# A four-layer network on one core: two-round line attention and a transposed operand in the second triangle

### Which function is being tuned?

```python
x = x + L0(_gn(x))          # line attention
x = x + L1(_gn(x))          # Fourier operator
x = x + L2(_gn(x))          # triangle, einsum('bkjd,bkid->bijd')
x = x + L3(_gn(x))          # triangle, einsum('bikh,bjkh->bijh')

# L0
q, k, v1, v2 = (_linear(ef, W, b) for W, b in ...)
qk = jnp.einsum('bild,bljd->bilj', q, k) * scale
a = jax.nn.softmax(qk, axis=-1)
ctx = jnp.einsum('bilj,bljd->bild', a, v2) * v1
out = _linear(ctx, Wo, bo)

# L3
z = _layernorm(pair, ln_g, ln_b)
a = (z @ Wa.T + ba) * jax.nn.sigmoid(z @ Ga.T + bga)
b = (z @ Wb.T + bb) * jax.nn.sigmoid(z @ Gb.T + bgb)
g_o = jax.nn.sigmoid(z @ Wg.T + bg)
t = jnp.einsum('bikh,bjkh->bijh', a, b)
t = _layernorm(t, lnh_g, lnh_b)
out = (t @ Wo.T + bo) * g_o
```

### Which lines change?

In the attention, GpSimd copies rows and cols of g + 2 ahead of normalising g; TensorE projects k and q two groups ahead, as separate steps, and v1 and v2 one group ahead; the output and its eviction follow two groups behind; q and k get two buffers, v1 and v2 four. VectorE evicts group g - 2's output between the two maxima. In layer 3, X holds its operand with the two token axes exchanged: the projection writes it at a stride of 128 floats, the staged weights come from Y, and the moving operand is read from X contiguously. Layer 2 keeps its program. The diff, cut:

```diff
-        q_sb, k_sb = sb("q", [P, B, CH // 2]), sb("k", [P, B, CH // 2])
-        v1_sb = sb("v1", [P, 2, B, CH // 2])
-        v2_sb = sb("v2", [P, 2, ROWS, P])
+        q_sb, k_sb = sb("q", [P, 2, B, CH // 2]), sb("k", [P, 2, B, CH // 2])
+        v1_sb = sb("v1", [P, 4, B, CH // 2])
+        v2_sb = sb("v2", [P, 4, ROWS, P])
...
                 def iteration(g, four):
+                    if within(g, 2):
+                        stage_rows(g + 2, (four + 2) % 4)
+                        stage_cols(g + 2, (four + 2) % 4)
                     if within(g):
                         for h in range(2):
                             normalise(g, four % 2, h)
-                    if within(g, 2):
-                        stage(g + 2, (four + 2) % 4)
...
             def _(pe):
...
                 def iteration(g, four):
                     if within(g):
-                        scores(g)
+                        scores(g, four % 2)
+                    if within(g, -2):
+                        output(g - 2)
+                    if within(g, 1):
+                        project_v1(g + 1, (four + 1) % 4)
                     if within(g, -1):
                         turn(g - 1, (four + 1) % 2)
                     if within(g, 1):
-                        project_qk(g + 1, (four + 1) % 4)
+                        project_v2(g + 1, (four + 1) % 4)
+                    if within(g, 2):
+                        project_k(g + 2, (four + 2) % 4)
                     if within(g, -1):
-                        context(g - 1, (four + 1) % 2)
-                    if within(g, 1):
-                        project_v(g + 1, (four + 1) % 4)
-                    if within(g, -1):
-                        output(g - 1)
+                        context(g - 1, (four + 3) % 4)
+                    if within(g, 2):
+                        project_q(g + 2, (four + 2) % 4)
...
             def _(act):
...
                 def iteration(g, four):
+                    if within(g, 1):
+                        take_qk(g + 1, (four + 1) % 2)
+                    if within(g):
+                        exponentials(g, four % 2, 0)
                     if within(g, -1):
                         act.wait_ge(s.l0_turned, 2 * g - 1)
                         act.copy(probs_t[:, 0].rearrange("p r n -> p (r n)"), turned[0][:, :]).then_inc(s.l0_turned_sb, 1)
                     if within(g):
-                        for h in range(2):
-                            exponentials(g, four % 2, h)
+                        exponentials(g, four % 2, 1)
                     if within(g, 1):
-                        take_qk(g + 1)
-                        take_v2(g + 1, (four + 1) % 2)
+                        take_v2(g + 1, (four + 1) % 4)
...
             def _(dve):
...
                 def iteration(g, four):
+                    if within(g, -2):
+                        context(g - 2, (four + 2) % 4)
                     if within(g):
                         maximum(g, 0)
+                    if within(g, -2):
+                        output(g - 2, (four + 2) % 4)
+                    if within(g):
+                        maximum(g, 1)
                     if within(g, -1):
                         dve.wait_ge(s.l0_turned, 2 * g)
                         dve.tensor_copy(probs_t[:, 1].rearrange("p r n -> p (r n)"), turned[1][:, :]).then_inc(s.l0_turned_sb, 1)
                     if within(g):
-                        maximum(g, 1)
-                    if within(g, -1):
-                        context(g - 1, (four + 1) % 2)
-                    if within(g):
                         inverse(g, four % 2, 0)
                     if within(g, 1):
-                        take_v1(g + 1, (four + 1) % 2)
+                        take_v1(g + 1, (four + 1) % 4)
                     if within(g):
                         inverse(g, four % 2, 1)
-                    if within(g, -1):
-                        output(g - 1, (four + 3) % 4)
...
-        x_rows = m.X[:, :].rearrange("p (r n) -> p r n", r=N)
-        x_cols = m.X[:, :].rearrange("p (r n) -> p n r", r=N)
+        x = m.X[:, :].rearrange("p (r n) -> p r n", r=N) if first else m.X[:, :].rearrange("p (n r) -> p r n", r=N)
+        x_cols = m.X[:, :].rearrange("p (r n) -> p n r", r=N) if first else m.X[:, :].rearrange("p (n r) -> p n r", r=N)
+        held, moving = (x_cols, y_cols) if first else (y_cols, x_cols)
...
-                                for q, view in enumerate((x_rows, y)):
+                                for q, view in enumerate((x, y) if first else (y, x)):
...
-                            pool.tensor_copy(m_st[:, four], x_cols[:, ds(g * ROWS, ROWS), :]).then_inc(s.tt_stage[0], 1)
+                            pool.tensor_copy(m_st[:, four], held[:, ds(g * ROWS, ROWS), :]).then_inc(s.tt_stage[0], 1)
...
-                            dve.tensor_copy(m_st[:, four], x_cols[:, ds(g * ROWS, ROWS), :]).then_inc(s.tt_stage[1], 1)
+                            dve.tensor_copy(m_st[:, four], held[:, ds(g * ROWS, ROWS), :]).then_inc(s.tt_stage[1], 1)
...
-                                               flat(y_cols[:, ds(g * ROWS + j, 1), :]), start=True, stop=True)
+                                               flat(moving[:, ds(g * ROWS + j, 1), :]), start=True, stop=True)
```

More of the change, by code:

```diff
@@ L363, in line_attention @@
         step = m.step
-        s = parallel_sems(m, "l0_weights l0_bias l0_bias_sb l0_cols l0_rows l0_begun l0_proj_qk l0_proj_v1 l0_proj_v2 l0_qk l0_v1 l0_v2 "
+        s = parallel_sems(m, "l0_weights l0_bias l0_bias_sb l0_cols l0_rows l0_begun l0_proj_qk l0_proj_v2 l0_qk l0_v1 l0_v2 "
                           "l0_scores l0_top l0_neg l0_exp l0_inv l0_probs l0_turned l0_turned_sb l0_ctx l0_ctx_sb l0_out l0_done")
@@ L402, in run @@
         def run(eng, iteration):
-            iteration(0, 0)
+            for g in range(2):
+                iteration(g, g)
             with eng.Fori(0, NCH // 4 - 1) as g4:
                 for four in range(4):
-                    iteration(4 * g4 + 1 + four, (1 + four) % 4)
-            for g in range(NCH - 3, NCH + 1):
+                    iteration(4 * g4 + 2 + four, (2 + four) % 4)
+            for g in range(NCH - 2, NCH + 2):
                 iteration(g, g % 4)
@@ L418, in _, with stage_rows, stage_cols @@
                 pool.sem_inc(s.l0_begun, 1)
-                def stage(g, four, start=False):
-                    if not start:
+                def stage_rows(g, four):
+                    if not isinstance(g, int) or g >= 2:
                         pool.wait_ge(s.l0_proj_v2, g - 1)
                     pool.tensor_copy(rows[:, four % 2], m.X[:, ds(g * CH, CH)]).then_inc(s.l0_rows, 1)
+                def stage_cols(g, four):
                     if not isinstance(g, int) or g >= 4:
@@ L438, in iteration @@
                             normalise(g, four % 2, h)
-                    if within(g, 2):
-                        stage(g + 2, (four + 2) % 4)
                 for g in range(2):
-                    stage(g, g, True)
+                    stage_rows(g, g)
+                    stage_cols(g, g)
                 run(pool, iteration)
@@ L455, in project, with project_k, project_q, project_v1 @@
                     return mm
-                def project_qk(g, four, start=False):
+                def project_k(g, four):
                     pe.wait_ge(s.l0_rows, g + 1)
-                    pe.wait_ge(s.l0_cols, g + 1)
-                    if not start:
+                    if not isinstance(g, int) or g:
                         pe.wait_ge(s.l0_qk, g)
                     pe.sem_inc(s.l0_begun, 1)
[L463 to L467, removed]
+                    project(0, slice(2 * N, 4 * N), "k", rows[:, four % 2])
+                def project_q(g, four):
+                    pe.wait_ge(s.l0_cols, g + 1)
+                    pe.sem_inc(s.l0_begun, 1)
+                    project(0, slice(0, 2 * N), "q", cols[:, four]).then_inc(s.l0_proj_qk, 1)
+                def project_v1(g, four):
+                    if not isinstance(g, int) or g:
                         pe.wait_ge(s.l0_v1, g)
                         pe.wait_ge(s.l0_v2, g)
+                    pe.sem_inc(s.l0_begun, 1)
+                    project(2, slice(0, 2 * N), "v1", cols[:, four])
+                def project_v2(g, four):
                     for r in range(ROWS):
@@ L473, in project_v, with scores @@
                     mm.then_inc(s.l0_proj_v2, 1)
-                    project(2, slice(0, 2 * N), "v1", cols[:, four]).then_inc(s.l0_proj_v1, 1)
-                def scores(g):
+                def scores(g, par):
                     if not isinstance(g, int) or g:
@@ L482, in scores @@
                             b, half, at = unit(h, r)
-                            mm = pe.matmul(scored[h][:, r * N:(r + 1) * N], q_sb[half, b, at], k_sb[half, b, at], start=True, stop=True)
+                            mm = pe.matmul(scored[h][:, r * N:(r + 1) * N], q_sb[half, par, b, at], k_sb[half, par, b, at],
```

(48 more changed lines are left out.)

### What did one profiled run look like?

The page is one execution under the profiler, slowest core; times in us unless marked ns, Lnnn a source line. Parts: engine busy times, 40 slices in busy tenths (PEclk is TensorE's granted clock), DMA queues, the critical chain, the costliest instruction groups (busy, mean ns, idle before and its releaser), DMA issues. The chain is left out here.

```text
span 2402.1 us, 51519 instructions
## 1 busy us (share of the span) xinstructions
PE 1869.0 (78%) x14100; PEld 1415.6 (59%) x14100; DVE 1663.9 (69%) x4126; ACT 1559.9 (65%) x3843; POOL 594.5 (25%) x653
## 2 busy tenths in 40 slices
PE   3999638677777999999879698000978886789998
PEld 2666427677766999998557576000356632357843
DVE  5777787799966888886445477776677387357246
ACT  2777513377778888887757586853866554676566
POOL 1444332155520000000600000032256421136211
PEclk9999969799999999999989899555999998899999
DMA  4000100300000000000000011531312143222057
GB/s 158 1 0 0 47 8 0 126 15 0 0 1 0 2 0 0 0 0 1 0 1 0 18 69 54 140 96 51 127 70 83 35 140 106 107 79 92 9 176 244
DMA packets 65009, 123.37 MB, mean 51 GB/s; under 512 B 10672, under 2 KB 13744, under 8 KB 63280
## 3 DMA queue, kind: packets, MB, share of 16 engines
q1 hardware_dynamic: 60624, 121.51, 14.6%
q10 hardware_dynamic: 4320, 1.09, 0.2%
HBM read 63.85 MB, written 58.72 MB: 51 GB/s over the span
## 5 line engine op out<-in xcount | busy, mean ns | idle before, releaser
L1351 PE MATMUL bank<-l_pt,X 128*128 128x128 f32 x2176 | 265.0, 275 | 0.0
L1285 DVE SCALAR_TENSOR_TENSOR X<-X 128x256 f32<-128x256 f32 x544 | 227.1, 479 | 45.9 <-ACT X L1314 45.7
L1351 PEld LDWEIGHTS bank<-l_pt,X 128*128 128x128 f32 x2176 | 253.7, 192 | 0.0
L1314 ACT ACTIVATE X<-X 128x256 f32 (+1 forms) x544 | 231.9, 500 | 3.3 <-PEq L1166 3.3
L1464 ACT ACTIVATE l_q<-X,l_pt 128x128 f32 (+1 forms) x384 | 157.2, 482 | 32.3 <-POOL l_q L1718 20.9
L1101 PE MATMUL bank<-X,l_q 128*128 128x128 f32 x1280 | 158.1, 280 | 12.5 <-DVE l_q L1022 10.5
L1101 PEld LDWEIGHTS bank<-X,l_q 128*128 128x128 f32 x1280 | 149.6, 194 | 15.3 <-DVE l_q L1022 10.8
L1393 POOL TENSOR_TENSOR Y<-Y,X 128x512 f32 x32 | 40.0, 1269 | 467.2 <-ACT X L1428 467.2
L1022 DVE SCALAR_TENSOR_TENSOR l_q<-X,l_q 128x256 f32<-128x256 f32 x288 | 147.8, 575 | 3.3 <-ACT l_q L1127 3.3
L2096 PE MATMUL bank<-l_ws_parts,l_pj_high 64*128 64x256 f32 x1024 | 127.3, 309 | 27.3 <-POOL l_pj_low L2081 13.2
L1340 PE MATMUL bank<-c_eye,X 128*128 128x128 f32 x1088 | 142.9, 275 | 6.1 <-DVE X L1285 6.1
(11 more groups left out here) (303 smaller groups left out, 5239.6 us busy)
## 6 DMA issues: line engine op xcount, KB each, us to landing
chunks_kept<-l_nz_x SPq DMA_DIRECT2D x64, 256.0 KB, 2.0
gates_kept<-l_pj_g SPq DMA_DIRECT2D x64, 256.0 KB, 2.0
l_ot_x<-chunks_kept SPq DMA_DIRECT2D x64, 256.0 KB, 3.5
l_ot_g<-gates_kept SPq DMA_DIRECT2D x64, 256.0 KB, 3.9
X<-in_x SPq DMA_DIRECT2D x4, 2048.0 KB, 14.3
x_kept<-Y SPq DMA_DIRECT2D x8, 1024.0 KB, 12.0
chunks_kept<-l_q SPq DMA_DIRECT2D x32, 256.0 KB, 2.0
l_q<-chunks_kept SPq DMA_DIRECT2D x32, 256.0 KB, 2.7
```

Source lines behind the costliest of these rows:

```text
L1285: last = dve.scalar_tensor_tensor(out=values[:, g % 2, n, :], in0=t.xs_flat[:, ds(2 * p + 1, 1), :].rearrange("p a n -> p (a n)"), scalar= ...
L1314: ins = act.activation(values[:, g % 2, n, :], t.xs_flat[:, ds(2 * p, 1), :].rearrange("p a n -> p (a n)"), ACT.Identity, scale=t.v[:, ds( ...
L1351: mm = pe.matmul(m.ps[4 + 2 * par + b][:, 0:N], v_sb[:, g % 2, b, n * P:(n + 1) * P], t.pt[:, b, 4 * g + n, :], start=(g == 0 and n == 0), ...
```

### How fast was the old version?

| what | value |
|---|---|
| time, median of 3 runs | 2403.34 us (2401.88 to 2408.96) |
| the profiled execution's own time | 2403.96 us |
| its span | 2402.1 us |
| busy: PE, DVE, ACT, POOL | 1869.0, 1663.9, 1559.9, 594.5 us |
| attention, 100 to 140 us: PE, DVE, ACT, POOL busy | 37.54, 28.62, 30.60, 18.63 of 40 us, PEclk 1.00 |
| attention, scores of two rounds in a row | begin at 155.84 and 163.26 us |
| in that round, q and k projections, then context | begin at 158.52, 158.97 and 159.54 us |
| attention, output eviction (L607) | 1123 ns each |
| layer 3, contraction, 2240 to 2250 us | PE 10.00, ACT 5.72 of 10 us, PEclk 1.00 |
| layer 3, projection, two chunks in a row (L2096) | begin at 2152.63 and 2155.47 us |

### What was predicted before the run?

Line attention was taken as bound by TensorE, and layer 3's contraction as keeping TensorE busy with strided reads. The terms -9, -19 and +5.5 us sum to -22.5 us, so 2381 us, range 2368 to 2393.

### Did it help?

Run time went down by 0.94%.

The kernel now takes 2380.53 us, median of 4 runs (2379.5 to 2383.14), against 2404.76 us before (2401.88 to 2408.96, 4 runs). The ratio is 0.9906 with a 95% interval of 0.9891 to 0.992: about 23 us less, 19 to 26 us by the interval.

A forecast was written before the change was run, and what follows sets the result against it.

The forecast's parts named there:

- -9 us for the attention: Line attention: TensorE's 0.49 us wait at q goes, less 0.1 and 0.1 us, so 0.29 us times 32 rounds.
- -19 us for layer 3's contraction: Layer 3's contraction: reading the moving operand contiguously takes it from 56.5 us to 37.5 us.
- +5.5 us for layer 3's projection: Layer 3's projection: writing X transposed takes 371 instead of 285 ns a write, 2 x 0.086 x 32.
- 1.17 us a chunk for layer 3: Layer 3's contraction: TensorE at 1.11 us and eviction at 1.04 us on two banks make about 1.17 us, 37.5 us in all.
- two of the four products of half a chunk: Layer 3's projection: two of a half's four writes lie on the loop TensorE, sigmoid, product, TensorE; +5.5 us.
- The mis-sized term: Line attention: the second transpose waits for an output eviction of 1.1 us, which follows a maximum; 0.1 us allowed.
- 0.29 us had been expected: Line attention: gain per round, 0.49 us of wait less 0.1 us for a group's start and 0.1 us for the transpose.

### Why the time fell by the 23 us predicted, and which terms were off

The forecast was 2381 us, the measured time is 2380.53 us; its three terms were -9 us for the attention, -19 us for layer 3's contraction and +5.5 us for layer 3's projection. **The main cause is the contiguous moving operand of layer 3's contraction**: its matmuls fell from a mean of 397 to 299 ns and the contraction from 56.5 to 41.4 us, 15 us less, and with layer 3's part of the change alone the kernel was 12 to 13 us faster (2393.28 against 2405.4 us). The Trainium skill, page "SBUF — State Buffer", section "Door 1: The DMA port swizzle", says that each access which moves to another 16-byte line of SBUF pays a penalty, and that float32 can be strided for free only up to 4 elements. The trace agrees: at a stride of 128 floats the instructions lasted 397 ns, contiguous 299 ns.

- **Contraction, -19 us predicted, -15 us measured.** The forecast took layer 2's 35.4 us for 32 chunks, 1.11 us each, as TensorE's own time, and got 1.17 us a chunk for layer 3. This is the step that failed. TensorE's own chunk is 0.89 us: with four banks instead of two, and nothing else changed, eight chunks took 7.14 us, layer 3's contraction 31.8 us, layer 2's 30.2 us and the kernel 2366.97 us. On two banks a chunk starts only when the one two before it is evicted, and layer 3's took 1.245 us. Layer 2's 1.11 us was a mean of a steady 1.02 us, held by the banks as well, and of a start at a granted clock of 0.50. Layer 3's contraction also starts at that clock after 5.60 us of waiting. That made its first four chunks 1.6 us longer, and the forecast had no term of its own for it: 32 chunks of 1.245 us are 39.8 us, and with the 1.6 us the 41.4 us measured.
- **Projection, +5.5 us predicted, +2.8 us measured.** The forecast let two of the four products of half a chunk count in full. The strided write did rise as forecast, from 285 to 375 ns. But a chunk grew only from 2.84 to 2.95 us (2141.24 to 2144.19 us in the trace after), 0.11 instead of 0.17 us. The four products of a half start 0.19 to 0.22 us apart both before and after, though they last 0.28 to 0.38 us, so they overlap and the longer write counts fully only where it is the last. This reading comes from the rows; no run isolates it.
- **Attention, -9 us predicted, 5.8 to 9.5 us less measured by its last context (7.7 us by the means of two traces without and three with the change's attention), and 3 us of that not from what was described.** The forecast said that GpSimd's late copy of `cols` held the q projection. That was right: with GpSimd's two tasks exchanged in the kernel before, and nothing else, the 0.49 us wait vanished, the steady round fell from 7.42 to 7.08 us and the kernel from 2405.4 to 2397.18 us. The round of the change takes 7.26 us, not the 7.13 us forecast. The mis-sized term is the wait of the second half of the transposes for VectorE's output eviction: 0.1 us was allowed, 0.22 us of idle TensorE was measured. Moving the projection of k ahead of the transposes removed it and brought the round to 7.08 us, though 0.33 us of waiting for VectorE's copy of the turned probabilities came in its place. 0.16 us times some 29 steady rounds is 4.6 us, where 0.29 us had been expected. Not forecast at all were 3.1 us in the first rounds, where TensorE had waited 2.67 us for k and then ran at a lower granted clock (0.66 on average, 1.00 after).
- **The sum.** The stages give -8, -15 and +3, some -20 us, at the small end of the measured interval of 19 to 26 us. Another 3 us or so lie in the stretch between the attention and layer 2's contraction, whose instructions are the same: 1573.4 to 1576.3 us in four traces with the change's attention, 1576.9 to 1579.8 us in three without. Its cause stays open. So the half microsecond between forecast and result is luck: the contraction gave 4 us and the attention 1 us less than forecast, the attention's own gain came in part from elsewhere, the projection cost 3 us less, and a stretch that the forecast left out gave the rest. The parts measured alone, 10 us and 12 to 13 us less, add up to the whole within their intervals.

The attention's deeper order (k and q projected two groups ahead, the output two behind, more buffers) was not needed for its gain. Alone it took 2395.86 us (ratio 0.9958, 0.9942 to 0.9974), exchanging two calls on GpSimd 2397.18 us (0.9965, 0.9954 to 0.9977): no difference that these runs can tell. By its steady round the exchange was ahead, 7.08 against 7.26 us.

### What carries over to other kernels?

Before deepening a pipeline, see which single instruction ends the wait and whether its engine can simply do it earlier: one exchange of two calls did what more buffers and a new order on four engines did. The duration of a stage per chunk is not the engine's speed while producer and consumer alternate on two banks: add production, eviction and the two hand-overs, divide by the number of banks, and compare that with each engine's own rate before a speed-up of one of them is priced. Here 0.89 us of matmuls, 1.06 us of eviction and 0.54 us left for both hand-overs made the 2.49 us of two chunks in layer 3; in layer 2, with an eviction of 0.60 us, 0.56 us were left of 2.05 us. A mean over a whole stage also hides a start at a lower clock, so take the pace from its middle. And when a data layout must be strided for somebody, give the stride to the engine with slack: here VectorE's writes paid 3 us for 15 us of TensorE's reads.

### What did the runs show of the hardware that was not expected?

- Layer 3's eviction lasts 1.06 us by the profile, but with four PSUM banks in turn nine in a row took 8.22 us and started 0.89 us apart: successive instructions of ScalarE overlap, and the length of one is not its rate. The same holds for VectorE's products of 0.28 us, which start 0.19 to 0.20 us apart.
- VectorE's negation of four elements a partition takes 0.17 us, but 0.66 to 0.72 us when GpSimd copies `cols`, and ends with that copy: at 160.87 us it began inside the copy of 160.43 to 161.51 us and ended at 161.53 us. The Trainium skill, "GPSIMD Engine Reference", section "1. Specifications", says that GpSimd's interfaces to SBUF are shared with VectorE, with contention for VectorE's instructions in a two-port mode or with two SBUF inputs; this trace agrees, with 0.5 us of delay in the round. The negation has one SBUF input, so by that page it would have to run in a two-port mode; that it did, no run shows.
- A wait of 2.67 us of TensorE in the second attention round was followed by scores of 2.08 us and a mean granted clock of 0.66 in that stretch; a wait of 1.21 us in the same place left them at 1.16 us and 1.00.
- At the lower clock the strided operand costs TensorE almost nothing. In the contraction before, with TensorE busy throughout, 5.00 us held 24 instructions at a granted clock of 0.50 and 24 again at 0.96. Contiguous, layer 2 had 21 in 4.00 us at 0.50, and with four banks layer 3 had 47 in 5.00 us at 1.00. So at full clock the stride doubles the time from one instruction to the next, from 0.11 to 0.21 us, while at 0.50 it hardly adds, 0.21 against 0.19 us:

```profile
2230.00:2235.00 5.00, 5.00 (x24) 5.00 (x25) 0.84 (x2) 2.08 (x2) 2.05 (x2) 0.50 0.00 0
2235.00:2240.00 5.00, 5.00 (x24) 4.74 (x24) 0.74 (x1) 3.06 (x3) 1.97 (x2) 0.96 0.00 0
...
2225.00:2230.00 5.00, 5.00 (x47) 5.00 (x47) 2.03 (x3) 5.00 (x6) 2.95 (x3) 1.00 0.00 0
```
